# Attention and routed experts on one core: the raw weights' place in SyncE's turn, four key staging blocks, and another order inside a step

## The diff under test

SyncE asks for the raw weights (load_raw) ahead of the query and key requests of its turn instead of behind them, some of them one turn earlier, and the expert slots are loaded in other turns. At the start the queries are put out and the second batch's keys are stored earlier. The rotated keys have four staging blocks instead of two. On TensorE an ordinary step (not routed) does both pairs' scores and the projection first, and the output product later; VectorE's maxima and inverses follow that order. GpSimd normalises the first pair before it rotates the queries, and splits the output weights of heads 2 and 3 one step earlier.

```diff
--- before.py
+++ after.py
@@ -190,7 +190,7 @@
 
                 krc = xa[:, 0, :].rearrange("p (n a s) -> p n a s", n=2, a=2)
                 krs = xa[:, 1, :].rearrange("p (n a s) -> p n a s", n=2, a=2)
-                k_out = xTs[:, 0, :].rearrange("p (n a s) -> p n a s", n=2, a=2)
+                k_out = [xTs[:, j // 2, :].rearrange("p (n a s) -> p n a s", n=2, a=2)[:, j % 2, :, :] for j in range(4)]
                 v_out = [kv_raw[:, n, :, :].rearrange("p (t g) n -> p t (g n)", t=2) for n in range(2)]
 
             exp_w = atmp("exp_w", [P, E, 3, KD, D])
@@ -469,7 +469,7 @@
                 for j in (2 * b, 2 * b + 1):
                     sp.wait_ge(key_add, j + 1)
                     for a in range(2):
-                        sp.dma_start(k_all[b, GH * (j % 2):GH * (j % 2) + GH, a, :, :], k_out[:, j % 2, a, :])\
+                        sp.dma_start(k_all[b, GH * (j % 2):GH * (j % 2) + GH, a, :, :], k_out[j % 4][:, a, :])\
                           .then_inc(key_out[j], 16)
 
             def values_out(b):
@@ -507,17 +507,17 @@
                 sp.dma_start(att_raw[:, :], attw[g]).then_inc(attw_in, 16)
 
             keys_out(0)
+            put_queries(*at(0))
             values_out(0)
-            put_queries(*at(0))
+            keys_out(1)
             load_keys(*at(0))
             get_queries(*at(0))
-            keys_out(1)
             values_out(1)
             put_queries(*at(1))
+            load_raw(1)
+            keys_out(2)
             load_keys(*at(1))
             get_queries(*at(1))
-            load_raw(1)
-            keys_out(2)
             values_out(2)
             keys_out(3)
             values_out(3)
@@ -547,19 +547,19 @@
                 sp.wait_ge(proj_ps, STEPS - HOMES + k + 1)
                 load_slot(k)
 
-            RAW_STEPS = {3: 2, 7: 3, 11: 4, 14: 5, 17: 6, 20: 7}
-            SLOT_STEPS = (4, 5, 6, 8, 9, 10, 12, 13, 15, 16)
+            RAW_STEPS = {3: 2, 6: 3, 10: 4, 14: 5, 17: 6, 20: 7}
+            SLOT_STEPS = (4, 7, 8, 11, 12, 15, 18, 20, 21, 22)
             for n in range(STEPS):
                 if n == 4:
                     sp.wait_ge(hl_set, B)
                     sp.wait_ge(acc_in, 48)
                     sp.wait_ge(rows_in, 16)
+                if n in RAW_STEPS:
+                    load_raw(RAW_STEPS[n])
                 if n + 2 < STEPS:
                     put_queries(*at(n + 2))
                     load_keys(*at(n + 2))
                     get_queries(*at(n + 2))
-                if n in RAW_STEPS:
-                    load_raw(RAW_STEPS[n])
                 if n in SLOT_STEPS:
                     load_slot(RAW_SLOT + 1 + SLOT_STEPS.index(n))
                 if n == LAST[0] + 2:
@@ -855,18 +855,22 @@
                 prv = None if is_step(n, 0) else before(*now)
                 prv2 = None if prv is None or is_step(n, 1) else before(*prv)
                 scores(*now, 0)
+                if not routed(n):
+                    scores(*now, 1)
                 if not is_step(n, STEPS - 2) and not is_step(n, STEPS - 1):
                     proj(*after(*after(*now)))
+                if prv and not routed(n):
+                    probT(*prv, 1)
+                    value(*prv, 0)
                 if is_step(n, LAST[2] + 2):
                     rows_T(0)
                 if is_step(n, STEPS - 2):
                     rows_T(2)
-                if prv:
+                if routed(n):
                     probT(*prv, 1)
                     value(*prv, 0)
-                if routed(n):
                     output(*prv2)
-                scores(*now, 1)
+                    scores(*now, 1)
                 if is_step(n, STEPS - 1):
                     ranks(0)
                     ranks(1)
@@ -1496,22 +1500,29 @@
                 first, both = slice(0, 2), slice(2, NT - 2)
                 at_first, at_both, then = (is_step(n, k) for k in (LAST[0] + 3, LAST[2] + 2, LAST[2] + 3))
                 maxima(*now, 0)
+                if not routed(n):
+                    maxima(*now, 1)
                 if then:
                     choose(0)
+                if not routed(n):
+                    inverse(*now, 0)
                 if not is_step(n, STEPS - 2) and not is_step(n, STEPS - 1):
                     columns(*after(*after(*now)))
+                if prv and not routed(n):
+                    value_lo(*prv, 0)
                 if not more:
                     choose(1)
                 if early_out:
                     residual(*prv2)
                 if at_first:
                     root_seed(first, 1)
-                inverse(*now, 0)
+                if routed(n):
+                    inverse(*now, 0)
                 if at_first:
                     root_step(first)
                 if then:
                     root_step(both)
-                if prv:
+                if routed(n):
                     value_lo(*prv, 0)
                 if not more:
                     residual(*prv2)
@@ -1519,7 +1530,8 @@
                     rows(1)
                 if at_both:
                     root_seed(both, 3)
-                maxima(*now, 1)
+                if routed(n):
+                    maxima(*now, 1)
                 if then:
                     rows(2)
                 if not more:
@@ -1721,10 +1733,11 @@
             def key_rope(j):
                 n = j % 2
                 pool.wait_ge(key_mul, j + 1)
-                if j >= 2:
-                    pool.wait_ge(key_out[j - 2], 32)
-                pool.tensor_tensor(k_out[:, n, 0, :], krc[:, n, 0, :], krs[:, n, 1, :], ALU.subtract)
-                pool.tensor_tensor(k_out[:, n, 1, :], krc[:, n, 1, :], krs[:, n, 0, :], ALU.add).then_inc(key_add, 1)
+                if j >= 4:
+                    pool.wait_ge(key_out[j - 4], 32)
+                out = k_out[j % 4]
+                pool.tensor_tensor(out[:, 0, :], krc[:, n, 0, :], krs[:, n, 1, :], ALU.subtract)
+                pool.tensor_tensor(out[:, 1, :], krc[:, n, 1, :], krs[:, n, 0, :], ALU.add).then_inc(key_add, 1)
 
             def normalise(i, g, b, c, p):
                 pool.wait_ge(inv_set, 2 * i + p + 1)
@@ -1747,9 +1760,9 @@
 
             def step(*now):
                 n, c = now[0], now[3]
+                normalise(*now, 0)
                 if not is_step(n, STEPS - 2) and not is_step(n, STEPS - 1):
                     rope(*after(*after(*now)))
-                normalise(*now, 0)
                 normalise(*now, 1)
 
                 if n < 2 * B + B:
@@ -1758,7 +1771,7 @@
                         split_proj_lo(g + 1) if g else split_proj_hi(1)
                     elif c == 1 and g == 0:
                         split_proj_lo(1)
-                    elif c == 2:
+                    elif c == (1 if g else 2):
                         split_out_hi(g + 1)
                         split_out_lo(g + 1)
                     elif c == 3:
```

## The computation

```python
# x (4, 256, 256), cond (4, 128); 32 query heads, 8 key/value heads of 64; 16 experts, top 4
def cond_stage(v, q, W3, b3, W2, b2):
    q_emb = relu(q @ W3 + b3)
    x = (n * v + sum(v, axis=1)) * q_emb[:, None, :]
    return relu(x @ W2 + b2)

def ffn(x, ln_w, ff_ln_w, wq, wk, wv, wo, wg, w1, w3, w2):
    h = rms(x, ln_w)
    q, k, v = h @ wq, h @ wk, h @ wv           # heads of 64
    q, k = rope(q, k)
    scores = where(causal, q @ k.T / sqrt(64), -1e30)
    attn = softmax(scores, -1)
    x = x + (attn @ v) @ wo
    h = rms(x, ff_ln_w)
    topv, topi = top_k(h @ wg, 4)
    weights = scatter(softmax(topv), topi)
    a = silu(h @ w1[e]) * (h @ w3[e])          # for each expert e
    return x + sum_e weights[e] * (a @ w2[e])

out = x + ffn(cond_stage(x, ...), ...)
```

## Where the time went without the edit

| | before |
|---|---|
| median of 3 runs | 604.46 us (601.56 to 606.62) |
| the profiled execution | 609.23 us, span 607.2 us |
| mean granted TensorE clock | 0.903 |
| TensorE matmul busy | 504.7 us (83%) |
| GpSimd busy | 337.8 us (56%) |
| VectorE busy | 287.8 us (47%) |
| ScalarE busy | 269.1 us (44%) |
| DMA | 68.79 MB, mean 113 GB/s |

### Its profile

One profiled execution on the slowest core, in us unless ns is written; L12 is line 12 of the kernel. 1 busy time (PEld: TensorE's weight loads), 2 busy tenths in 40 slices (PEclk: granted clock), 3 DMA queues, 4 the chain that ended last, 5 costly groups with the idle time before them and its releaser, 6 DMA issues.

```text
span 607.2 us, 10537 instructions
## 1 busy us (share of the span) xinstructions
PE 504.7 (83%) x3236; PEld 363.0 (60%) x3237; DVE 287.8 (47%) x773; ACT 269.1 (44%) x888; POOL 337.8 (56%) x377
## 2 busy tenths in 40 slices
PE   2798288799699696969889997996897999999970
PEld 2597166577477474757667775774554666556540
DVE  7764136435355253534535565766363333333331
ACT  6532245446356363545546664563352333333320
POOL 3644455456446465646457453334546878887871
PEclk9899678979899699998979998897698999999995
DMA  9824432235345253432322345321314555555558
GB/s 292 137 91 121 163 114 73 92 121 188 97 137 174 94 177 102 164 117 71 114 61 85 89 146 183 99 88 56 94 35 72 91 82 84 83 89 82 84 66 225
DMA packets 58097, 68.79 MB, mean 113 GB/s; under 512 B 13906, under 2 KB 52436, under 8 KB 58036
## 3 DMA queue, kind: packets, MB, share of 16 engines
q1 hardware_dynamic: 47940, 54.45, 29.5%
q0 software_dynamic: 9024, 12.71, 13.2%
q10 hardware_dynamic: 1088, 1.05, 0.5%
HBM read 45.01 MB, written 24.24 MB: 114 GB/s over the span
## 4 chain that ended last, share of the span: by engine, by line
PE 56%; issue 12%; POOL 9%; DVE 9%; DMA 8%; ACT 4%; SPq 1%; POOLq 0%; ACTq 0%; DVEq 0%
PE psum L922 12%; PE psum L708 6%; PE psum L601 6%; PE psum L720 6%; PE psum L944 5%; PE psum L735 5%; PE psum L602 5%; PE psum L603 5%; POOL prob L1734 4%; DMA acc<-o_sb,token 3%; DMA q_part<-rot 2%; ACT prob L1062 2%; PE psum L701 2%; PE psum L907 2%; DVE nmax L1301 1%
## 5 line engine op out<-in xcount | busy, mean ns | idle before, releaser
L1062 ACT ACTIVATE prob<-psum,nmax 128x128 f32<-128x128 f32 (+1 forms) x256 | 104.3, 419 | 112.2 <-DVE nmax L1301 112.2
L1734 POOL TENSOR_TENSOR prob<-prob,rinv 128x256 f32<-128x256 f32 (+1 forms) x128 | 103.0, 828 | 51.1 <-DVE rinv L1308 51.1
L1301 DVE TENSOR_REDUCE nmax<-psum 128x2 f32<-128x256 f32 (+1 forms) x128 | 65.4, 553 | 73.7 <-PE psum L708 72.7
L720 PE MATMUL psum<-sm,prob 128*128 128x128 f32 x384 | 60.8, 299 | 46.0 <-POOL prob L1734 46.0
L922 PE MATMUL psum<-exp_w,xtT 128*128 x188 | 93.5, 621 | 1.2 <-ACT xtT L1159 1.0
L1802 POOL DMA_INDIRECT acc<-o_sb,token x47 | 73.9, 1573 | 18.6 <-issue 8.1
L720 PEld LDWEIGHTS psum<-sm,prob 128*128 128x128 f32 x384 | 47.3, 153 | 53.0 <-POOL prob L1734 48.5
L1070 ACT ACTIVATE pT<-psum 128x768 f32<-128x768 f32 x64 | 52.2, 816 | 56.0 <-PE psum L720 56.0
L708 PE MATMUL psum<-kT,qT 64*128 64x128 f32 (+1 forms) x512 | 65.7, 379 | 0.0
L1718 POOL TENSOR_TENSOR rot<-rc,rs_ 128x256 f32<-128x256 f32 x32 | 23.2, 726 | 70.9 <-DVE rs_ L1276 62.3
L735 PE MATMUL psum<-pT,v_sb 128*64 128x256 f32 (+1 forms) x512 | 56.9, 344 | 2.8 <-DVE oT_lo L1312 2.8
(11 more groups left out here) (209 smaller groups left out, 1050.9 us busy)
## 6 DMA issues: line engine op xcount, KB each, us to landing
exp_w<-in_expw SPq DMA_DIRECT2D x16, 768.0 KB, 5.4
q_part<-rot SPq DMA_DIRECT2D x64, 128.0 KB
qT<-q_part SPq DMA_DIRECT2D x32, 256.0 KB, 3.7
att_raw<-in_attw SPq DMA_DIRECT2D x8, 640.0 KB, 5.1
kT<-k_all SPq DMA_DIRECT2D x32, 128.0 KB
k_all<-xTs SPq DMA_DIRECT2D x16, 128.0 KB
v_all<-kv_raw SPq DMA_DIRECT2D x4, 512.0 KB, 6.9
v_sb<-v_all SPq DMA_DIRECT2D x32, 64.0 KB, 7.6
```

What stands on the lines that cost most here:

```text
L720: mm = pe.transpose(psum[:, PT_BANK + h, blk * P:(blk + 1) * P], prob[:, p, h, blk * P:(blk + 1) * P], ident)
L1062: ins = act.activation(prob[:, p, h, keys], psum[:, score_bank(i, p, h), keys], ACT.Exp, bias=nmax[:, p, t, h:h + 1], accum_out=rsum[:, p, ...
L1301: ins = dve.tensor_reduce(nmax[:, p, t, :], psum[:, score_banks(i, p), t * P:t * P + (t + 1) * P], X, ALU.max, negate=True)
L1734: ins = pool.tensor_tensor(pr, pr, rinv[:, p, t, :, None].to_broadcast([P, 2, w]), ALU.mult)
```

## Expected

The prediction took TensorE to bound the attention steps between about 75 and 330 us, except where idle for normalised probabilities. Its terms summed as 604.5 - 44.5 - 12 - 8 + 16 = 556 us, range 540 to 580.

## Measured

New time over old: 0.9299, so faster.

The changed kernel takes 560.67 us (median of 4 runs, 558.60 to 562.74) against 603.01 us (4 runs, 599.00 to 606.62) for the kernel before. The ratio is 0.9299, 95% interval 0.9226 to 0.9373. The prediction was 556 us, range 540 to 580.

What follows compares the result with a forecast made beforehand.

Steps and rivals of the forecast that it cites:

- The main cause: GpSimd's six waits for att_raw, 44.5 us, arise because SyncE requests it after the queries' round trip; nearly all should go.
- The saved wait: In the attention steps, nearly all of GpSimd's 44.5 us in six waits for the raw weights was to be saved.
- The clock term: TensorE's matmuls after each stall run at its lower clock: 2 us of slow work per stall, 12 us in six.
- The start: At the start a key rotation waited 11.35 us for its staging block; four blocks were to save 8 us.
- The 16 us given back: GpSimd rotates queries behind the first normalisation, leaving almost no slack before the scores: 0.6 us lost over some 28 turns.
- The step that failed: In each step, GpSimd rotating the queries behind the first normalisation was to make the rotation about 2 us later.
- Its way to 610 us: Later queries and raw loads before their stores make SyncE the bound, 70 us given back; slower by over 1%: 0.04.

## Looking back

### Why the prediction was right, and where its terms were not

**The main cause was named rightly.** The kernel became faster because the raw attention weights are asked for before SyncE waits out the round trip of the queries, and not behind it. Moving that request alone in the kernel before took it from 604.12 to 571.81 us; putting it back in the changed kernel took it from 560.67 to 604.51 us, a ratio of 0.9997 (0.9969 to 1.0025) to the kernel before. GpSimd's waits for the weights fell from 44.5 us in six to 2.2 us in three. They came to 58.9 us when the request was put back; with it two of the six loads went back to their old, later turns.

**The saved wait was over-counted.** The prediction took the 44.5 us that GpSimd waited as time saved. TensorE sets the pace of the steps, and each of its six idle stretches was shorter than GpSimd's: at one stall GpSimd waited 7.9 us and TensorE 5.8 us. TensorE had work for 6.2 us of GpSimd's wait, and then stood idle for 4.2 us more after the weights had landed, while GpSimd split, rotated and normalised. Over 19 steps with all six stalls its idle time fell from 31.96 to 2.85 us, so the term was 29 us. The prediction had TensorE's waits for probabilities too, 45.6 us in eight, and took them for the same thing as the 44.5 us; but only six of them, 32.0 us, were the stalls, and the other two lay at the start (11.8 us the longer). When the request was put back in the changed kernel, GpSimd waited 58.9 us and TensorE still only 31.1 us in the 19 steps. GpSimd's wait names the cause, TensorE's has the size.

**The clock term was right, a little small by itself.** The prediction added 12 us for matmuls at the lower clock after six stalls, from eight score matmuls of 1.65 us and of 0.93 us. Over the 19 steps the same 1376 matmul records were busy 177.11 us before and 165.34 us after, 11.8 us less, while the mean granted clock rose from 0.90 to 1.00 of 2.4 GHz. With the request alone moved and the order inside the step unchanged they were busy 163.44 us (1373 records), 13.7 us less; the new order takes back about 2 us of that at the same clock. Around one stall before, the clock was 0.50 (the level of 1.2 GHz) from 205 to 210 us, in a stretch that began with TensorE idle and waiting (5.8 us in all), and 1.00 from 214 us on. The Trainium skill, "TensorE: Matmul & The Clock Gate", section "What's actually happening", says that "the default state is throttled, and activity releases the throttle"; by that rule the gain is more than the idle time, and the trace agrees with the 11.8 us.

**The start showed no gain, not 8 us.** The prediction took 8 of the 11.35 us that a key rotation waited for its staging block. With two blocks and the old order of the first requests put back, the changed kernel took 559.76 us, no more than the 560.67 us of the full change. Two waits of 4.1 us for the queries of steps 1 and 2 took the place of one wait of 9.95 us for probabilities; the round trip of the queries was the next limit.

**The 16 us given back had the wrong sign.** The prediction charged 0.6 us in each of 28 turns because GpSimd rotates the queries behind the first normalisation, so that they would come late. The queries do come nearly late: one set went from its store's request at 182.14 us through its load at 188.47 us to the scores at 192.45 us. But between 100 and 280 us TensorE waited 0.6 us for them in all, and its idle time of every kind in the 19 steps was 2.85 us. In the four plain steps from the queries of step 24 to those of step 28 the new order took 35.07 us and the old one 34.17 us, 0.2 us a step instead of 0.6.

Against this stands what the new order gains. With the whole order inside the step put back the kernel took 566.87 us, 6 us more, and TensorE waited 7.3 us for the low parts of the weights between 100 and 280 us, where it waits for none of them now. With GpSimd alone rotating first it took 576.58 us (0.9528 of before against 0.9299): the first pair's probabilities then came half a microsecond late in nearly every step (9.9 us in 19 waits, 100 to 280 us). The step that failed was that the rotation would start earlier when placed first: it waits for the columns of the projection, which now stands behind both pairs' scores. On the trace these were ready at 153.55 us and the first normalisation ended at 154.05 us, so there was only 0.5 us to win by it against, by an estimate from the same rows, 2.5 us of delay for the probabilities. (The prediction's 0.6 us in each of 28 turns make 16.8 us, which it wrote as 16.) Its way to 610 us, every turn of SyncE the bound, rested on the same step and did not come.

**So the sum was close because errors cancelled, and that was luck.** The prediction had 44.5 + 12 + 8 - 16 = 48.5 us: 15 us too much for the stalls and 8 us too much for the start against 16 us charged for an order that gains. The measured medians differ by 42.3 us, and the traces give 29 + 12 us in the 19 steps. The two profiled executions differ by 47.5 us, the rest being 3.3 us ahead of the 19 steps and 3.3 us after them (285.74 us from the queries of step 24 to the end before, 282.39 us after); but the profiled execution of the kernel before is 6.2 us over its median, and with the request put back the changed kernel took 280.95 us after them, so no gain behind the 19 steps is shown. What the new order gains inside the 19 steps (2.3 us) is in the 41.

**What stays open.** The request moved alone gave 571.81 us and the full change with the old order inside the step 566.87 us. These 5 us belong to the start under the old order, two loads of raw weights in earlier turns with earlier splits, and the expert loads in later turns; they were not told apart. The start did move the queries of step 5 between these two (115.00 and 111.42 us), while it did not under the new order (109.48 and 109.12 us). It is also open how the gain of the new order divides among TensorE, VectorE and GpSimd, since every mixed order that was run was slower than either pure one.

### What to carry to other kernels

An engine that issues transfers in program order makes every request wait for what the requests before it wait for: put a load whose buffer is already free ahead of a wait for a round trip, not behind it. Read the cause of a stall from the engine that waits for the data, but its size from the idle time of the engine that sets the pace, and add what its clock loses afterwards. Take a reordering of a step on all engines or on none: here it was worth 4 to 7 us on three engines and cost about 14 to 16 us (by the ratios) where one or two of them kept the old order.

### What the runs showed of the hardware

The clock took a share that its short stalls did not suggest. Six idle stretches of at most 5.9 us in 209 us (31.96 us idle in all) lowered the mean granted clock to 0.90. The matmuls took 177.11 us; in the same order and without the stalls they took 163.44 us at a mean clock of 1.00, 13.7 us less. In the changed kernel the mean clock was 1.00 from 109 to 277 us.

The round trip of the queries through HBM is long against its size. In the changed kernel SyncE asked for the store (two transfers of 128 KB) at 182.14 us and asked for the load at 188.47 us, 6.3 us later; in the first 3.2 us of these it was issuing the store and the loads of keys and values, the rest it waited. From the load's request to the scores' start at 192.45 us there are 4.0 us more. The Trainium skill, "DMA: Bandwidth & Descriptors", section "Anatomy of one DMA — SWDGE (gpsimd) path", puts a fixed cost of about 2.0 us on a transfer that GpSimd issues and says that it is mostly the receipt from the target memory. These transfers are issued by SyncE, and no run here took the 6.3 us apart into such parts. Store and load together, 10.3 us to the scores, are longer than a step of 8.8 us (queries of steps 26, 27 and 28 loaded at 294.90, 303.62 and 312.38 us), and TensorE still waited only 0.6 us for queries between 100 and 280 us, because they are projected two steps ahead.
